# A cross attention without maximum products: 14 query blocks over all keys, and a running maximum taken from the scores

## The diff under test

The queries go in seven blocks a sequence of 200 or 240, fourteen in all. A block's scores for all twelve chunks stand in six PSUM banks at once, two chunks to a bank. The scores are made in two goes. `before_max` makes two of the three terms, each bank as soon as the exponential of the block before has emptied it, and VectorE keeps the maximum over the banks in SBUF (`running`). TensorE transposes it (`max_columns`, four transposes), VectorE reduces it (`columns`), TensorE turns it into a row (`row`, two transposes) and ScalarE copies the row into q_hi (`take_row`). Then `after_max` adds the third term, with the row of minus the maximum in it. One exponential a bank writes the full values to SBUF, ScalarE copies four chunks at a time to the rounded high part, and the low parts are made by GpSimd, those of the last block by VectorE. The values of a block are made while the next but one is begun. The buffers of the raw context are single instead of double, and the second sequence's preparation on ScalarE and GpSimd is put between the blocks.

```diff
...
-    WIDTHS = [2 * P, 3 * P, 448, 4 * P]
-    NB, WIDEST = len(WIDTHS), 4 * P
-    BLOCKS = [[(sum(widths[:i]), width) for i, width in enumerate(widths)] for widths in (WIDTHS, WIDTHS[::-1])]
-    BSTEPS = NCH // 2
-    STEPS = NB * BSTEPS
-    LAG = 2
-    YHEADS = [(0, 2), (2, 4), (4, 6), (6, 8), (8, 10), (10, 13), (13, 14), (14, 16)]
-    RING = 3
-    PIECES = 3
-    PW = 482
-    PIECE_AT = [0, PW, NK - PW]
-    T_PARTS = [slice(0, 2 * PW), slice(2 * PW, NT)]
+    WIDTHS = [[200, 200, 240, 240, 240, 240, 240], [240, 240, 240, 240, 240, 200, 200]]
+    NB, WIDEST, SLOT = len(WIDTHS[0]), 240, 256
+    BLOCKS = [(b, sum(WIDTHS[b][:k]), WIDTHS[b][k]) for b in range(B) for k in range(NB)]
+    LASTB = B * NB - 1
+    TRIOS, EACH, PAIRS = 3, 4, NCH // 2
+    FULL_RING, RING, LOW_RING = 4, 6, 4
+    YHEADS = [(0, 2), (2, 4), (4, 7), (7, 9), (9, 12), (12, 14), (14, 16)]
+    T_PARTS = [slice(0, 8 * P), slice(8 * P, NT)]
...
+        full = sb("full", [P, FULL_RING, EACH, WIDEST])
+        pr_hi = sb("pr_hi", [P, RING, EACH, WIDEST], F32R)
+        pr_lo = sb("pr_lo", [P, LOW_RING, EACH, WIDEST], F32R)
...
-        neg_cols = sb("neg_cols", [P, EARLY, DC + 1])
-        maxes = [sb(f"maxes{n}", [P, NT_MAX, PIECES]) for n in range(2)]
-        negmax = [sb(f"negmax{n}", [P, NT_MAX], F32R) for n in range(2)]
+        tops = two("tops", [P, 2, WIDEST])
+        neg_cols = sb("neg_cols", [P, 2, DC + 1])
...
+        scores_at = banks[:, 0:PAIRS, :].rearrange("p b (a q) -> p b a q", a=2)
+        OUT, MISC = 6, 7
...
-            def move_rows(n, part):
-                sp.wait_ge(neg_done, part if n == 0 else NB + part)
-                for tile, column, at in row_moves(n, part):
-                    sp.dma_start(q_hi[n][DC:DC + 1, at:at + P - column].bitcast(F32),
-                                 negmax[n][column:P, tile:tile + 1].bitcast(F32)).then_inc(row_in_s[n], 16)
-            for part in (1, 2, 3):
-                move_rows(0, part)
...
-            def low_probs(n):
-                r, width = n % RING, BLOCKS[0][n // BSTEPS][1]
-                pool.wait_ge(exp_done, exps(n))
-                pool.wait_ge(hi_done, exps(n))
-                at_least(pool, pv_done, n - RING + 1)
-                nc.gpsimd.tensor_tensor(out=pr_lo[:, r, :, 0:width], in0=full_probs(width),
-                                        in1=pr_hi[:, r, :, 0:width].bitcast(F32), op=ALU.subtract).then_inc(pool_lo_done, 1)
+            def low(g, p):
+                i, width = trio(g, p), BLOCKS[g][2]
+                if i in LOW_BY_DVE:
+                    return
+                pool.wait_ge(hi_done, i + 1)
+                at_least(pool, pv_done, i - LOW_RING + 1)
+                each = EACH
+                if p == TRIOS - 1:
+                    each, rows = EACH - 1, slice(LOW_AT, LOW_AT + REST)
+                    low_ready(pool, i - 1)
+                    chain.link(nc.gpsimd.tensor_tensor(out=pr_hi[rows, i % RING, each, 0:width], in0=full[rows, i % FULL_RING, each, 0:width],
+                                                       in1=pr_hi[rows, i % RING, each, 0:width].bitcast(F32), op=ALU.subtract))
+                nc.gpsimd.tensor_tensor(out=pr_lo[:, i % LOW_RING, 0:each, 0:width], in0=full[:, i % FULL_RING, 0:each, 0:width],
+                                        in1=pr_hi[:, i % RING, 0:each, 0:width].bitcast(F32), op=ALU.subtract).then_inc(pool_lo_done, 1)
...
+            for g in range(LASTB + 1):
+                for p in range(TRIOS):
+                    low(g, p)
+                if g == 1:
+                    padding(1)
+                    last_ones(1)
+                elif g == 2:
+                    power(1, 1)
+                elif g == 3:
+                    split_T(1)
+                elif g == 5:
+                    split_N(1)
+                elif g == 6:
+                    pool.wait_ge(ffn_in_s, 16 * 4)
+                    for n in range(B):
+                        residual(n)
+                elif g == 8:
+                    pool.wait_ge(ost_in_s, 16 * len(STACKED))
+                    pool.wait_ge(rst_in_s, 16 * len(STACKED))
+                    nc.gpsimd.tensor_tensor(out=o_st, in0=o_st, in1=r_st, op=ALU.mult).then_inc(on_done, 1)
+                elif g == 10:
+                    ffn_input(0)
...
+            def take_row(g):
+                b, at, width = BLOCKS[g]
+                act.wait_ge(row_ready, g + 1)
+                nc.scalar.activation(q_hi[b][DC:DC + 1, at:at + width], banks[DC:DC + 1, MISC, 0:width],
+                                     ACT.Copy).then_inc(row_taken, 1)
+            def exps(g, j):
+                i, width, two_of = trio(g, j // 2), BLOCKS[g][2], slice(j % 2 * 2, j % 2 * 2 + 2)
+                act.wait_ge(st_ready, pair(g, j) + 1)
+                if j % 2 == 0 and i >= FULL_RING:
+                    low_ready(act, i - FULL_RING)
+                nc.scalar.activation(full[:, i % FULL_RING, two_of, 0:width], scores_at[:, j, :, 0:width], ACT.Exp,
+                                     scale=float(DH) ** -0.5).then_inc(exp_done, 1)
+            def high(g, p):
+                i, width = trio(g, p), BLOCKS[g][2]
+                act.wait_ge(exp_done, pair(g, 2 * p + 1) + 1)
+                at_least(act, pv_done, i - RING + 1)
+                nc.scalar.activation(pr_hi[:, i % RING, :, 0:width], full[:, i % FULL_RING, :, 0:width],
+                                     ACT.Copy).then_inc(hi_done, 1)
...
+            for g in range(LASTB + 1):
+                take_row(g)
+                if g >= 2:
+                    evacuate(g - 2)
+                for j in range(PAIRS):
+                    exps(g, j)
+                    if g == LASTB and j % 2:
+                        high(g, j // 2)
+                for slot in FILLS[g]:
+                    for what, n, j, _ in slot:
                         if what == "q":
+                            high_q(n, j)
                         elif what == "g":
                             take("g", j)
+                if g < LASTB:
+                    for p in range(TRIOS):
+                        high(g, p)
+                if g == 0:
+                    self_exp(1)
+                if 1 <= g < 3:
+                    for part in (2 * g - 2, 2 * g - 1):
+                        high_T(1, part, PARTS)
+                if 3 <= g < 5:
+                    for part in (2 * g - 6, 2 * g - 5):
+                        high_N(1, part)
+            evacuate(LASTB - 1)
...
-                elif what == "max":
-                    t, p = divmod(j, PIECES)
-                    nc.vector.tensor_reduce(maxes[n][:, t, p:p + 1], here[:, 0:PW], AX.X,
-                                            ALU.max).then_inc(misc_free, 1)
-                    for first, end in NEG_PARTS[n]:
-                        if j == end * PIECES - 1:
-                            freed(dve, use)
-                            nc.vector.tensor_reduce(negmax[n][:, first:end], maxes[n][:, first:end, :], AX.X, ALU.max,
-                                                    negate=True).then_inc(neg_done, 1)
...
+            def running(g, j):
+                width = BLOCKS[g][2]
+                dve.wait_ge(early_ready, pair(g, j) + 1)
+                now = tops[g % 2][:, :, 0:width]
+                if j == 0:
+                    at_least(dve, cols_ready, g - 1)
+                    step = nc.vector.tensor_copy(now, scores_at[:, j, :, 0:width])
+                else:
+                    step = nc.vector.tensor_tensor(now, scores_at[:, j, :, 0:width], now, ALU.max)
+                if j < PAIRS - 1:
+                    link(step)
+                else:
+                    step.then_inc(tops_done, 1)
+            def columns(g):
+                dve.wait_ge(cols_ready, g + 1)
+                nc.vector.tensor_reduce(neg_cols[:, :, DC:DC + 1], banks[:, MISC, :].rearrange("p (t k) -> p t k", t=2),
+                                        AX.X, ALU.max, negate=True).then_inc(neg_done, 1)
+            def low(g, p):
+                i, width = trio(g, p), BLOCKS[g][2]
+                if i not in LOW_BY_DVE:
+                    return
+                dve.wait_ge(hi_done, i + 1)
+                at_least(dve, pv_done, i - LOW_RING + 1)
+                each = EACH
+                if p == TRIOS - 1:
+                    each, rows = EACH - 1, slice(LOW_AT, LOW_AT + REST)
+                    nc.vector.tensor_tensor(pr_hi[rows, i % RING, each, 0:width], full[rows, i % FULL_RING, each, 0:width],
+                                            pr_hi[rows, i % RING, each, 0:width].bitcast(F32), ALU.subtract)
+                nc.vector.tensor_tensor(pr_lo[:, i % LOW_RING, 0:each, 0:width], full[:, i % FULL_RING, 0:each, 0:width],
+                                        pr_hi[:, i % RING, 0:each, 0:width].bitcast(F32), ALU.subtract).then_inc(lo_done, 1)
...
+            for g in range(LASTB + 1):
+                items = [item[:3] for slot in FILLS[g] for item in slot]
```

(224 more changed lines are left out.)

437 lines of the change are left out of this document (108 added, 329 removed).

## The computation

```
q = (x @ Wq).reshape(B, Nq, h, dh)          # 16 x 100 x 16 heads x 64
k = (context @ Wk).reshape(B, Nk, h, dh)    # context 16 x 1444 x 96
v = (context @ Wv).reshape(B, Nk, h, dh)
scores = jnp.einsum('bqhd,bkhd->bhqk', q, k) * scale
attn = jax.nn.softmax(scores, axis=-1)
out = jnp.einsum('bhqk,bkhd->bqhd', attn, v).reshape(B, Nq, h * dh)
return out @ Wo + bo
```

## Baseline

| | |
|---|---|
| Time (median of 3 runs) | 161.33 us |
| The profiled execution: span of its slowest core | 159.7 us |
| Spans of the eight cores | 158.2 to 159.7 us |
| TensorE busy, products (PE) | 154.1 us, 97% |
| VectorE (DVE) busy | 116.9 us, 73% |
| ScalarE (ACT) busy | 98.5 us, 62% |
| GpSimd (POOL) busy | 43.5 us, 27% |
| Granted TensorE clock | 1.00 on all cores |
| Maximum products in the steps (L1055) | 72 of 482 columns, 27.6 us busy |

### Profiler output for the unedited kernel

How to read it: one execution, slowest core, us unless ns; L and a number is a source line. 1 busy time by engine, 2 the same in 40 slices (tenths; PEclk the granted TensorE clock), 3 DMA queues, 4 the chain that set the end, 5 groups by cost and what they waited for, 6 DMA issues and landing times.

```text
span 159.7 us, 2657 instructions; the slowest of 8 cores (158.2 to 159.7 us)
## 1 busy us (share of the span) xinstructions
PE 154.1 (97%) x927; PEld 130.5 (82%) x927; DVE 116.9 (73%) x230; ACT 98.5 (62%) x154; POOL 43.5 (27%) x63
## 2 busy tenths in 40 slices
PE   8989989999999999999999999999999999999994
PEld 5666769899899988887777777778888989989973
DVE  2678897789476887678787779968687655656763
ACT  4417885697885667558746675675755265766450
POOL 2412996304609995000000000002400008500001
PEclk9999999999999999999999999999999999999999
DMA  4999750000000000620000023013000000000000
GB/s 101 211 225 306 222 118 9 5 0 2 0 0 4 2 0 0 141 60 0 0 1 0 0 53 103 7 51 105 0 0 4 0 0 0 4 0 15 0 0 13
DMA packets 8902, 7.04 MB, mean 44 GB/s; under 512 B 4546, under 2 KB 7834, under 8 KB 8890
## 3 DMA queue, kind: packets, MB, share of 16 engines
q1 hardware_dynamic: 8890, 6.88, 17.8%
HBM read 5.35 MB, written 0.11 MB: 34 GB/s over the span
## 4 chain that ended last, share of the span: by engine, by line
PE 80%; DVE 8%; DMA 8%; issue 2%; SPq 2%; ACT 0%
PE banks L1215 30%; PE banks L1252 29%; PE banks L1055 9%; DMA wvo<-in_wvo 6%; DVE maxes L795 3%; PE banks L1048 3%; PE banks L1102 2%; DMA q_hi<-negmax 2%; PE banks L1091 2%; DVE pr_lo L970 1%; PE banks L1161 1%; PE banks L1130 1%; SPq L417 1%; PE banks L1171 1%; PE banks L1022 1%
## 5 line engine op out<-in xcount | busy, mean ns | idle before, releaser
L707 ACT ACTIVATE pr_hi<-banks 128x768 fp32r<-128x768 f32 (+4 forms) x50 | 40.7, 814 | 42.9 <-PE banks L1215 42.7
L795 DVE TENSOR_REDUCE maxes<-banks 128x1 f32<-128x482 f32 x72 | 45.6, 652 | 18.0 <-PE banks L1055 17.8
L970 DVE TENSOR_TENSOR pr_lo<-banks,pr_hi 128x896 fp32r<-128x896 f32 (+6 forms) x42 | 38.8, 926 | 7.6 <-ACT banks L709 7.5
L709 ACT ACTIVATE banks<-banks 128x896 f32<-128x896 f32 (+4 forms) x42 | 35.4, 842 | 0.0
L1055 PE MATMUL banks<-cT_hi,q_hi 96*128 96x482 f32 x72 | 27.6, 386 | 0.0
L1252 PE MATMUL banks<-pr_hi,cN_hi 128*97 128x256 f32 (+3 forms) x96 | 26.6, 345 | 0.6 <-ACT pr_hi L707 0.6
L1215 PE MATMUL banks<-q_lo,cT_hi 96*128 96x256 f32 (+3 forms) x96 | 27.0, 363 | 0.1
L1215 PE MATMUL banks<-q_hi,cT_hi 97*128 97x256 f32 (+3 forms) x96 | 25.9, 351 | 0.4 <-DMA q_hi<-negmax 0.3
L1215 PE MATMUL banks<-q_hi,cT_lo 96*128 96x256 f32 (+3 forms) x96 | 25.3, 345 | 0.0
L1252 PE MATMUL banks<-pr_lo,cN_hi 128*97 128x256 f32 (+3 forms) x88 | 24.2, 347 | 0.0
L1252 PE MATMUL banks<-pr_hi,cN_lo 128*96 128x256 f32 (+3 forms) x88 | 23.8, 344 | 0.0
(11 more groups left out here) (160 smaller groups left out, 153.8 us busy)
## 6 DMA issues: line engine op xcount, KB each, us to landing
cN_raw<-in_ctx SPq DMA_DIRECT2D x2, 528.0 KB
wqk<-in_wqk SPq DMA_DIRECT2D x2, 448.0 KB, 8.6
wvo<-in_wvo SPq DMA_DIRECT2D x2, 448.0 KB, 9.9
cT_raw<-in_ctxT SPq DMA_DIRECT2D x1, 568.5 KB, 13.6
G_st<-G SPq DMA_DIRECT2D x2, 192.0 KB, 2.7
cT_raw<-in_ctxT SPq DMA_DIRECT2D x1, 361.5 KB, 10.1
q_hi<-negmax SPq DMA_DIRECT2D x22, 0.5 KB, 2.0
o_st<-o_sb SPq DMA_DIRECT2D x2, 150.0 KB, 2.3
```

What stands on the lines that cost most here:

```text
L707: nc.scalar.activation(pr_hi[:, s % RING, part, 0:width], pair[:, part, :], ACT.Exp, scale=float(DH) ** -0.5).then_inc(hi_done, 1)
L709: nc.scalar.activation(full[:, part, :], pair[:, part, :], ACT.Exp, scale=float(DH) ** -0.5).then_inc(exp_done, 1)
L795: nc.vector.tensor_reduce(maxes[n][:, t, p:p + 1], here[:, 0:PW], AX.X, ALU.max).then_inc(misc_free, 1)
L970: low = nc.vector.tensor_tensor(pr_lo[:, r, part, 0:width], probs[:, part, :], pr_hi[:, r, part, 0:width].bitcast(F32), ALU.subtract)
```

## Measured

Slower: a run takes 21.3% more time than it did.

The kernel takes 196.66 us (median of 4 runs, 195.52 to 205.98) against 161.57 us before, a ratio of 1.213 (95% interval 1.205 to 1.220): 35 us slower. The run of 205.98 us had one die at clocks of 0.77 to 0.83 and is not in the ratio. Forecast were 159.9 us and a range up to 169 us.

What follows compares the result with a forecast made beforehand. The prediction took TensorE's sum of products to bound the cross attention, busy almost without a gap: 161.3 - 7.4 (net products) + 2 (block idling) + 3 (first block) + 1 (end) = 159.9 us, range 154 to 169 us.

Steps and rivals of the forecast that it cites:

- idle time (6 us in its sum): TensorE idle or added time in the cross attention: 2 us over the blocks, 3 in the first, 1 at the end.
- The loop through the maximum: Next block's first term needs the bank an exponential empties: about 4.3 us with latencies, against 4.0 us of TensorE products.
- 0.3 us of idle time a block: TensorE's wait for six exponentials in each block, up to 4 us in all, of which fillers cover half.
- the first block: No values to fill in: exponentials, last maximum, columns and row take about 7 us, 3 us of them idle.
- a sum that fits: In a block of 240, GpSimd needs 7.1 us against 8.4 us of TensorE.
- The 72 maximum products: Products removed from TensorE in the cross attention, 72 x 0.22 = 15.9 us, all on the path.
- scores and values: Cross-attention products keep 224,000 columns, 102 us, as 980 products of 200 or 240 columns instead of 560.
- the transposes: Six added on TensorE per block, 84 in all, at 0.1 us each: 8.5 us.
- the saving: Net on TensorE, maximum products removed less transposes added: 7.4 us less.
- The rival that the prediction named: Product spacing stays at 0.118 us: 980 take 116 us, not 102, total about 173 us; slower by over 0.5%: 0.40.
- The end: The last block ends on high and low parts, 1 us more.

## Afterwards

### Why the prediction was wrong

The kernel became 35 us slower (161.6 to 196.7 us), where it was forecast slightly faster (159.9 us). The 35 us have three parts, each about a third:

| Part | us | Shown by |
|---|---|---|
| TensorE at half clock on the slowest core, behind idle time | about 12.5 | 196.7 us down to 183.6 and 184.2 us with idle products in the early gaps and all cores at full clock |
| TensorE waits for the running maximum | about 10 | cores at full clock go from 180.4 to 170.5 us when two of six banks (the keys of the last four chunks) are left out of the maximum |
| The first blocks and the start, less what was saved on products | about 12 | what is left with both: 173.6 against 161.8 us |

**The clock was taken as full.** This step cost the most: every duration of the forecast was a duration at 2.4 GHz. It did forecast idle time (6 us in its sum), but priced it at its length. On core 0 the granted clock was at 0.54 right behind a stretch of 2.5 us in which TensorE was busy for 0.01 us, and at 0.50 till 76 us of the span. Before that it had been at 0.50 from 19 to 46 us, behind 4.5 us in which TensorE was busy for 3.0. The core ended at 194.1 us with a mean clock of 0.903; the one that was at half for only 7 us ended at 183.1 us with 0.981. That idle time is the cause and not a companion was tested both ways. Products of ones in the gaps, with all waits left in, gave most cores their clock back and took 8 us off the time. With the gaps around the first row of maxima filled too, it was 12.5 us in two of four runs, and about 9 us in the other two, in which one core still fell to 0.972. And the kernel before, with TensorE held up three times, lost 12.0 us for 7.7 us of pauses and showed 0.97 to 0.98 on all cores. Not every gap does it: the stand-still of 2.5 us left one core of eight at 1.00, and the 1.2 us that TensorE stands in each full block left the clock at 1.00 on all of them. The Trainium skill, "TensorE: Matmul & The Clock Gate", section "A second HAM failure mode: psum-queue depth-cycling", tells of a kernel in which frequent short idle spells between groups of products made the clock oscillate. Core 0's first fall, behind waits of at most 0.6 us, agrees with that; the full blocks, with their 1.2 us, don't show it. The eight cores fall at different places and for 7 to 27 us at a time, and the metric takes the worst of them; what decides the place and the length is open.

**The loop through the maximum was priced on the wrong engine.** The prediction let ScalarE's exponentials (six of 0.57 us) set the pace and found 0.3 us of idle time a block, half of it covered. The exponentials did take 0.58 us. But VectorE's running maximum takes longer: six operations of 0.68 us with a split of q among them, 4.6 us one after the other, and it starts 0.7 us behind TensorE's first score product. TensorE has 4.2 us of products for the same time. It stood 1.2 us in a full block, which lasted 10.6 us. With two of the six operations left out it lasted 9.2 us, the wait was gone, and the kernel was 10 us faster. That is more than the 7.7 us of the nine waits, as a block got 1.4 us shorter for a wait of 1.2 us. The forecast had no term for this chain in the full blocks.

**The early blocks behind the first were priced too low.** For the first block 7 us were forecast, 3 us of them idle. From one row of maxima to the next it took 11.3 us on the core at nearly full clock (20.8 to 32.1 us). The filler products that took the place of the waits measure the idle time: 32 of them in the first block, 32 x 0.112 = 3.6 us, so its idle time was forecast nearly right. What was not in the sum is the rest: 24 before the value products of the next two blocks, which waited for VectorE's split of q to empty their bank, and 24 before the transposition that waits for the second sequence's normalisation. In all it is 80 x 0.112 = 9.0 us. That last wait runs through GpSimd: the reciprocal root stands in its queue behind parts of the block's low parts (2.2, 0.7 and 1.7 us), and the prediction had noted GpSimd's load only as a sum that fits.

**The products saved less than forecast.** The 72 maximum products (15.9 us) are gone, as forecast. But a score product of 200 columns follows the last after 0.112 us and not 0.091 us, the same as at 240: with 128 columns of weights the spacing stops shrinking, while the value products with 97 columns of weights went down to 0.093 us. So scores and values take 504 x 0.112 + 340 x 0.111 + 136 x 0.093 = 106.8 us instead of 102.4 us, the transposes 14 x 0.5 = 7 us instead of 8.5 us, and the saving is about 4.5 us, not 7.4 us. The Trainium skill, "TensorE: Matmul & The Clock Gate", section "LDWEIGHTS (loading the stationary operand)", has the loading time grow with the columns of the weights, by an estimate from it 107 ns for 128 and 81 ns for 97; both spacings lie above these, and the first only just. That the weights set the spacing is argued from these two widths; no run changed them alone. The rival that the prediction named, a spacing that stays at 0.118 us, was right in kind and named too large.

**What was right:** the times of the single operations on ScalarE and GpSimd, and that both engines fit beside TensorE on average (busy 53% and 62% of the span). The sum of shares just doesn't say when something arrives.

The last third, 12 us, is the difference between the kernel before and the one with both the fillers and the shorter maximum. Read on core 4 it is made up of 9.0 us of idle time in the early blocks, a first exponential 2.4 us later (22.5 against 20.1 us), and 1.2 us of waits for VectorE further on (0.8 and 0.4 us), less 4.5 us on products: 8 us. The end, for which 1 us was forecast, is as long as before (8.1 us behind the last value product, against 8.3 us). Some 3 to 4 us stay without a measured owner; a full block without waits takes 9.2 us where its products add up to 8.9 us, so part of it may lie where products of different kinds follow one another. No run took this third apart.

### What to carry to other kernels

When TensorE is busy without a gap at full clock, a change that opens gaps can cost more than the gaps. Here one of 2.5 us did on seven of eight cores, and 1.2 us once in 10.6 us did not. Look at the granted clock of every core, not only at the busy share, and fill what can't be removed with idle products. When a separate computation is replaced by a chain through another engine, add up that engine's operations from the first input to the last output and hold them against the products that can be made meanwhile, block by block; a busy share of 50% (VectorE here) says nothing on it. Before products are made narrower, look for rows at the new width: with 128 columns of weights, 200 columns took as long as 240 here.

### What the runs showed of the hardware

- Float32r products with 128 columns of weights keep a spacing of 0.112 us at 200 as at 240 moving columns; with 97 columns of weights it is 0.093 us at 200 and 0.111 us at 240. There was no jump in price under 256 columns (0.12 us at 256).
- After a stretch with TensorE busy 0.42 of 3 us, the kernel before went on at 0.57 for 3 us and at 0.87 for the next 3, and was then back at 1.00; the changed kernel, after 2.5 us of standing still, stayed at 0.50 for about 9 us on core 0. The same program fell on some cores and not on others: behind the same 2.5 us seven cores fell and one kept 1.00, and in one run with fillers six of eight kept 1.000 and two fell to a mean of 0.963, 6 us longer each.
- The clock was also at half for 27 us behind 4.5 us in which TensorE was busy for 3.0 us and no wait was over 0.6 us (core 0).
